# Three attention blocks and a feed-forward layer: a new opening order and banks, later loads issued one by one, value-bias rows computed in two rounds

## The edit

On TensorE, the queries of tile 2 and the values of tile 1 now come ahead of the first turned scores of tile 0; before, they came behind the scores of tile 1. Tile 1's queries go to `ot_bank` and tile 2's keys to `tail_bank`, so `pt_bank` is free of projections and its first user waits for none of them; ScalarE's keys of tiles 1 and 2 now wait for the queries in the same bank. ScalarE takes the values of tile 0 ahead of tile 2's keys, and tile 2's queries ahead of its first exponentials. The values of tile 2 are taken by VectorE, behind the shifts of tile 1; before, ScalarE took them in round 1. The weights of layers 1 and 2 become two loads, and they, the second half of x and the two feed-forward weights are issued behind the scores of given tiles. The value-bias rows were two products in round 3 and one addition in round 4; now one product is in round 2 (added in 4) and one in round 9 (added in 10).

```diff
+BY_DVE = 2
+B_V_AT = (2, 9)
+B_V_ADDED_AT = (4, 10)
...
         def k_at(g):
             if g.n < 3:
-                return [score_banks[:, 0, 0:P], ot_bank[:, 0:P], pt_bank[:, 0:P]][g.n]
+                return [score_banks[:, 0, 0:P], ot_bank[:, 0:P], tail_bank[:, 0:P]][g.n]
             return proj_bank[:, 0:P]
         def q_at(g):
             if g.n < 3:
-                return [score_banks[:, 1, 0:P], pt_bank[:, P:2 * P], tail_bank[:, P:2 * P]][g.n]
+                return [score_banks[:, 1, 0:P], ot_bank[:, P:2 * P], tail_bank[:, P:2 * P]][g.n]
             return proj_bank[:, P:2 * P]
...
+        def wait_values(engine, n):
+
+            if n == BY_DVE:
+                engine.wait_ge(v_by_dve, 1)
+            else:
+                engine.wait_ge(v_ready, n + 1 - (n > BY_DVE))
...
-            sp.dma_start(w_kqv[:, :, :, :].rearrange("p l m d -> p (l m d)"), a["weights"][:, W_KQV:W_O])\
-                .then_inc(w_later_loaded, 16)
+            sp.wait_ge(scored, 3)
+            load_later(1)
+            sp.wait_ge(scored, 4)
             load_x(1)
+            sp.wait_ge(scored, 6)
+            load_later(2)
+            sp.wait_ge(scored, 8)
             sp.dma_start(w_1[:, :], a["weights"][:, W_1:W_2]).then_inc(w_ff_loaded, 16)
+            sp.wait_ge(scored, 10)
             sp.dma_start(w_2[:, :, :].rearrange("p c d -> p (c d)"), a["weights"][:, W_2:W_2 + FF])\
...
             def project_values(g):
                 if g.n == 0:
                     pe.wait_ge(w_v0_loaded, 16)
-                elif g.n == 1:
-                    pe.wait_ge(k_ready, 2)
+                elif g.n < 3:
+                    pe.wait_ge(q_ready, g.n + 1)
...
-            def project_b_v():
+            def project_b_v(n):
 
                 pe.wait_ge(w_out_loaded, 16)
-                pe.wait_ge(shift_ready[0], 4)
-                for n in range(ATTN - 1):
-                    last = nc.tensor.matmul(score_banks[:, 0, 2 * P + n * P:2 * P + (n + 1) * P],
-                                            b_v(n + 1).to_broadcast([P, P]), w_o[:, n, :], start=True, stop=True)
-                last.then_inc(b_v_projected, 1)
+                pe.wait_ge(shift_ready[0], B_V_AT[n] + 1)
+                nc.tensor.matmul(score_banks[:, 0, (n + 2) * P:(n + 3) * P], b_v(n + 1).to_broadcast([P, P]),
+                                 w_o[:, n, :], start=True, stop=True).then_inc(b_v_projected, 1)
...
             score(Tile(0))
             project_keys(Tile(1))
             project_queries(Tile(1))
+            project_values(Tile(0))
             project_keys(Tile(2))
+            project_queries(Tile(2))
+            project_values(Tile(1))
             pe.wait_ge(ident_set, 1)
-            project_values(Tile(0))
             turn_scores(Tile(0), 0)
             score(Tile(1))
-            project_queries(Tile(2))
-            project_values(Tile(1))
             project_values(Tile(2))
             turn_scores(Tile(0), 1)
...
             def take_keys(g):
                 if g.n == 0:
                     act.wait_ge(first_keys, 1)
-                elif g.n == 1:
-                    act.wait_ge(first_keys, 2)
-                elif g.n == 2:
-                    act.wait_ge(first_keys, 3)
+                elif g.n < 3:
+                    act.wait_ge(first_queries, g.n + 1)
...
             take_queries(Tile(1))
-            take_keys(Tile(2))
             take_values(Tile(0), 0)
             take_values(Tile(0), 1)
+            take_keys(Tile(2))
+            take_queries(Tile(2))
             exponentials(Tile(0), 0)
-            take_queries(Tile(2))
             take_values(Tile(1), 0)
             take_values(Tile(1), 1)
...
-                if i == 1:
-                    take_values(Tile(2), 0)
-                    take_values(Tile(2), 1)
...
+            def take_values(g):
+
+                dve.wait_ge(projected, g.n + 1)
+                dve.wait_ge(v_ones, 2)
+                for b in range(2):
+                    for e in range(2):
+                        last = nc.vector.tensor_scalar(head_values(g, b, e), values(g, b, e), 0.0, None, ALU.max)
+                last.then_inc(v_by_dve, 1)
...
                 shift(Tile(i), 1)
+                if i == 1:
+                    take_values(Tile(BY_DVE))
```

More of the change, by code:

```diff
@@ L153, in build @@
         w_v0_loaded = sem("w_v0_loaded")
-        w_later_loaded = sem("w_later_loaded")
+        w_later_loaded = [sem("w_layer1_loaded"), sem("w_layer2_loaded")]
         w_out_loaded = sem("w_out_loaded")
@@ L184, in build @@
         v_ready = sem("v_ready")
+        v_by_dve = sem("v_by_dve")
         k_spread = sem("k_spread")
@@ L316, in load_turned, with load_later @@
                     .then_inc(turned_loaded[n], 16)
+            def load_later(layer):
+                first = W_KQV + (layer - 1) * 3 * D
+                sp.dma_start(w_kqv[:, layer - 1, :, :].rearrange("p m d -> p (m d)"),
+                             a["weights"][:, first:first + 3 * D]).then_inc(w_later_loaded[layer - 1], 16)
             def load_x(n):
@@ L346, in turn_inputs @@
                 wait_normed(pe, g.n - TILES)
-                pe.wait_ge(v_ready, g.n - 1)
+                wait_values(pe, g.n - 2)
                 if g.n > TILES:
@@ L359, in project_keys @@
                     pe.wait_ge(in_copied, g.n - TILES + 1)
-                if g.n == TILES:
-                    pe.wait_ge(w_later_loaded, 16)
+                if g.layer and g.tile == 0:
+                    pe.wait_ge(w_later_loaded[g.layer - 1], 16)
                 if g.n == 1:
@@ L364, in project_keys @@
                 elif g.n >= 3:
-                    pe.wait_ge(v_ready, g.n if g.n > 3 else 1)
+                    wait_values(pe, g.n - 1 if g.n > 3 else 0)
                 last = nc.tensor.matmul(k_at(g), w_of(g, 0), kv_in(g), start=True, stop=True)
-                if g.n < 3:
+                if g.n == 0:
                     last.then_inc(first_keys, 1)
@@ L380, in project_queries @@
                                             start=False, stop=True)
-                if g.n == 0:
+                if g.n < 3:
                     last.then_inc(first_queries, 1)
@@ L419, in turn_scores @@
                     pe.wait_ge(pt_ready[1], g.n)
-                else:
-                    pe.wait_ge(k_ready, 3)
                 for c in range(HP):
@@ L427, in weigh_values @@
             def weigh_values(g):
-                pe.wait_ge(v_ready, max(g.n, 1) + 1)
+                wait_values(pe, max(g.n, 1))
                 if g.n:
@@ L447, in turn_back @@
                 if g.n == 0:
-                    pe.wait_ge(v_ready, 3)
+                    wait_values(pe, 2)
                 else:
@@ L483, in f_turn @@
                 else:
-                    pe.wait_ge(v_ready, G - 1)
+                    wait_values(pe, G - 2)
                     pe.wait_ge(in_copied, G - TILES)
@@ L496, in f_hidden @@
                     pe.wait_ge(w_ff_loaded, 32)
-                    pe.wait_ge(v_ready, G)
+                    wait_values(pe, G - 1)
                 if f == 1:
@@ L573, in _ @@
                 turn_scores(Tile(i), 0)
-                if i == 3:
-                    project_b_v()
+                if i in B_V_AT:
+                    project_b_v(B_V_AT.index(i))
                 score(Tile(i + 1))
@@ L897, in lay_mask, with add_b_v @@
                     .then_inc(mask_laid, 1)
-            def add_b_v():
-                dve.wait_ge(b_v_projected, 1)
+            def add_b_v(n):
+                dve.wait_ge(b_v_projected, n + 1)
                 dve.wait_ge(shifts_added, 1)
-                old = wide[:, R_OUT:R_OUT + ATTN - 1, :].rearrange("p n d -> p (n d)")
-                nc.vector.tensor_tensor(old, score_banks[:, 0, 2 * P:4 * P], old, ALU.add).then_inc(rows_ready, 1)
+                old = wide[:, R_OUT + n, :]
+                nc.vector.tensor_tensor(old, score_banks[:, 0, (n + 2) * P:(n + 3) * P], old, ALU.add)\
+                    .then_inc(rows_ready, 1)
             nc.vector.memset(ot_bank[:, 0:2 * P], 0.0).then_inc(ot_zeroed, 1)
@@ L918, in _ @@
                 maxima(Tile(i))
-                if i == 4:
-                    add_b_v()
+                if i in B_V_ADDED_AT:
+                    add_b_v(B_V_ADDED_AT.index(i))
                 shift(Tile(i), 0)
                 shift(Tile(i), 1)
+                if i == 1:
+                    take_values(Tile(BY_DVE))
                 if exists(i - 2):
@@ L1010, in bias @@
             def bias(g):
-                if g.n == 0:
-                    pool.wait_ge(rows_ready, 1)
+                if g.tile == 0 and g.layer < ATTN - 1:
+                    pool.wait_ge(rows_ready, g.layer + 1)
                 wait_normed(pool, g.n)
```

## The program it belongs to

```python
def reference(x, ctx, mask, ...):
    # layer 0: cross-attention, relu on q, k and v, rows of queries masked, no output projection
    q, k, v = relu(x @ Wq + bq), relu(ctx @ Wk + bk), relu(ctx @ Wv + bv)
    x = layernorm(softmax(where(mask, q @ k.T / sqrt(8), 1e-9)) @ v + x) * gamma + beta
    # then a decoder block on that x
    y = layernorm(x + mha(x, x, sa)) * g1 + b1                # layer 1: self-attention, biases, output projection
    y = layernorm(y + mha(y, ctx, ca)) * g2 + b2              # layer 2: cross-attention, keys and values from ctx
    return layernorm(y + relu(y @ ff_w1 + b_1) @ ff_w2 + b_2) * g3 + b3
```

## Where the time went without the edit

| what | before |
|---|---|
| median of 3 runs | 119.18 us (118.62 to 119.42) |
| the profiled execution, span of the slowest core | 117.7 us (cores: 115.6 to 117.7) |
| TensorE (PE) busy | 109.6 us, 93% |
| VectorE (DVE) busy | 98.6 us, 84% |
| ScalarE (ACT) busy | 93.3 us, 79% |
| GpSimd (POOL) busy | 80.7 us, 69% |
| moved by DMA | 4.38 MB; shares of 0.98 from 10 to 14 us, 0.46 from 14 to 18, 0.02 from 18 to 22 |

### Its profile

One profiled execution on the slowest core, in us unless ns is written; L12 is line 12 of the kernel. 1 busy time (PEld: TensorE's weight loads), 2 busy tenths in 40 slices (PEclk: granted clock), 3 DMA queues, 4 the chain that ended last, 5 costly groups with the idle time before them and its releaser, 6 DMA issues.

```text
span 117.7 us, 4941 instructions; the slowest of 8 cores (115.6 to 117.7 us)
## 1 busy us (share of the span) xinstructions
PE 109.6 (93%) x1796; PEld 90.1 (77%) x1796; DVE 98.6 (84%) x252; ACT 93.3 (79%) x302; POOL 80.7 (69%) x186
## 2 busy tenths in 40 slices
PE   6799988999999999999999999999999999999920
PEld 6667856976778777779877888777898789999920
DVE  5235846989999999999999999999999984977991
ACT  2326688889999999999999999999988868687700
POOL 5208042576888889988979787887878334989661
PEclk9999999999999999999999999999999999999997
DMA  5799940000000000000000000000000000000121
GB/s 67 193 255 271 272 151 4 8 0 6 3 0 8 0 6 0 8 0 6 0 6 0 6 0 6 6 0 6 0 6 3 6 0 6 3 25 22 31 58 45
DMA packets 3833, 4.38 MB, mean 37 GB/s; under 512 B 345, under 2 KB 3042, under 8 KB 3810
## 3 DMA queue, kind: packets, MB, share of 16 engines
q1 hardware_dynamic: 3520, 3.87, 12.3%
q10 hardware_dynamic: 290, 0.21, 0.6%
HBM read 3.55 MB, written 0.52 MB: 35 GB/s over the span
## 4 chain that ended last, share of the span: by engine, by line
PE 75%; POOL 7%; DVE 5%; issue 4%; DMA 3%; ACT 3%; POOLq 1%; SPq 0%; ACTq 0%; DVEq 0%
PE pt_bank L423 19%; PE score_banks L409 13%; PE ot_bank L439 11%; PE proj_bank L366 5%; PE proj_bank L389 4%; PE tail_bank L453 4%; PE proj_bank L374 4%; DMA with_w_q<-first_q 3%; PE ot_bank L463 3%; PE tail_bank L472 3%; PE proj_bank L350 2%; ACT Vx L672 2%; POOL f_rstd L998 2%; PE proj_bank L506 2%; POOL a_rstd L998 1%
## 5 line engine op out<-in xcount | busy, mean ns | idle before, releaser
L989 POOL TENSOR_TENSOR Kx<-KT,own_head 128x256 f32<-128x256 f32 x47 | 28.7, 630 | 18.5 <-ACT KT L649 17.8
L808 DVE TENSOR_REDUCE row_max<-score_banks 128x16 f32<-128x1024 f32 x24 | 29.1, 1211 | 7.3 <-PE score_banks L409 7.1
L816 DVE TENSOR_TENSOR shifted<-score_banks,row_max 128x512 f32<-128x512 f32 x48 | 30.9, 686 | 0.8
L423 PE MATMUL pt_bank<-ident,shifted 128*128 128x128 f32 x192 | 29.5, 276 | 0.6 <-ACT PT L681 0.6
L681 ACT ACTIVATE PT<-pt_bank 128x512 f32<-128x512 f32 x48 | 28.9, 603 | 1.2 <-PE pt_bank L423 1.1
L423 PEld LDWEIGHTS pt_bank<-ident,shifted 128*128 128x128 f32 x192 | 21.7, 141 | 2.2 <-issue 0.9
L672 ACT ACTIVATE Vx<-proj_bank 64x64 f32<-64x64 f32 x88 | 19.6, 223 | 1.0 <-PE proj_bank L393 0.2
L439 PEld LDWEIGHTS ot_bank<-PT,Vx 128*18 128x18 f32 x768 | 11.2, 97 | 8.8 <-issue 8.6
L409 PE MATMUL score_banks<-Kx,QT 32*64 32x256 f32 x384 | 17.0, 409 | 0.1
L439 PE MATMUL ot_bank<-PT,Vx 128*18 128x64 f32 x768 | 15.4, 221 | 0.0
L998 POOL TENSOR_TENSOR a_rstd<-a_var_eps,neg_half 128x1 f32<-128x1 f32 x24 | 13.6, 568 | 2.0
(11 more groups left out here) (123 smaller groups left out, 215.4 us busy)
## 6 DMA issues: line engine op xcount, KB each, us to landing
wide_rows<-wide SPq DMA_DIRECT2D x1, 704.0 KB, 11.2
xcT<-turned SPq DMA_DIRECT2D x1, 512.0 KB, 6.9
state<-x SPq DMA_DIRECT2D x2, 256.0 KB, 10.6
w<-weights SPq DMA_DIRECT2D x2, 256.0 KB, 10.1
out<-state SPq DMA_DIRECT2D x8, 64.0 KB, 1.5
w_kqv<-weights SPq DMA_DIRECT2D x1, 384.0 KB, 11.4
xcT<-turned SPq DMA_DIRECT2D x1, 256.0 KB, 4.8
with_w_k<-first_k ACTq DMA_DIRECT2D x1, 137.0 KB, 2.5
```

Source lines behind the costliest of these rows:

```text
L423: last = nc.tensor.transpose(pt_bank[:, c * P:(c + 1) * P], shifted[:, g.par, h, 2 * c:2 * c + 2, :], ident[:, :])
L808: nc.vector.tensor_reduce(row_max[:, g.par, :, :].rearrange("p g (r h) -> p (g r) h", h=OWN), every, AX.X, ALU.max).then_inc(max_ready, 1)
L816: nc.vector.tensor_tensor(shifted[:, g.par, h, :, :].rearrange("p (r h) k -> p r h k", h=OWN), scores(h), top.to_broadcast([P, 2, OWN, S]) ...
L989: last = nc.gpsimd.tensor_tensor(Kx[:, g.par, b, :, :], keys, own, ALU.mult)
```

## A guess before measuring

TensorE was taken to bound the steady rounds (20.00 of 20.00 us busy), leaving only the first rounds: tile 4's keys at about 17.1 instead of 18.19, plus 0.1 for bias, about 1.2 us of 119.18, gives 117.9 us (117.0 to 119.0).

## Measured

Faster: a run takes 1.3% less time than it did.

The changed kernel takes 117.64 us (median of 4 runs, 117.31 to 117.91) where the kernel before took 119.30 us (median of 4 runs). The ratio is 0.9869, with a 95% interval of 0.9832 to 0.9906: faster by 1.3%; the two medians differ by 1.66 us. The profiled execution took 117.91 us, and its slowest core is core 5.

What follows compares the result with a forecast made beforehand.

Steps and rivals of the forecast that it cites:

- ScalarE's 0.92 us behind tile 4's keys: Between 14 and 18 us, ScalarE's 0.92 us for tile 2's values holds back tile 4's keys (18.19 us); VectorE takes it over.
- Price of the projections moved forward: Opening: tile 2's queries and tile 1's values, moved ahead of tile 1's scores, make these end about 1.0 us later.
- What it wins there should be kept as a shift: Rounds behind the opening: the first rounds' gain, about 1.2 us in all, stays as a shift of everything behind.
- One bias product fewer early, worth 0.1 us: Early rounds: one value-bias product fewer there adds about 0.1 us to the gain.
- Loads off the path: Later loads cost nothing: the DMA share falls to 0.46, then almost nothing, long before layer 1 wants its weights.
- The way to a slower kernel: Opening: moved projections run at the early, slower rate, tile 1's scores come 1.5 to 2 us later; about 119.9 us.

## Afterwards

### Why the prediction was right, and where its steps were off

The prediction was 117.9 us, between 117.0 and 119.0, with 0.5 for faster by over 1%; measured were 117.64 us and 1.3%. The outcome was right, and the main cause is the one that it named, the first rounds. That the time came within 0.3 us of the forecast is in part luck: the opening won 2.39 us where about 1.2 was forecast, above all because the price of the moved projections was put too high, and the rounds behind it gave a net 0.67 back, where nothing was to be lost.

**Main cause.** The opening order and tile 2's values on VectorE together took away TensorE's gap in the first rounds. From the row maxima of tile 1 to those of tile 2 the kernel before took 4.66 us and the changed one 3.48; this stayed at 3.48 us when the values, the loads and the bias rows were each put back alone, so by elimination it belongs to the order, the banks and their waits, which no run put back. The traces show how: before, ScalarE's second half of tile 0's exponentials stood behind tile 2's queries and tile 1's values and came at 14.27 us in the slowest core, and TensorE waited 0.55 us for it (0.54 or 0.55 on all 8 cores); in the changed kernel it came at 13.04. One thing in this is not the order: before, ScalarE took tile 2's queries only when tile 2's values were projected too (`act.wait_ge(projected, 3)`), about 1.0 us after the queries were there; now it waits for the queries alone. No run separates this wait from the order. From tile 2 to 3 it took 4.44 us before and 3.67 after; with only tile 2's values put back on ScalarE it took 4.57 us, and tile 1 to 23 grew by 0.88 us. With only the bias rows put back, tiles 1 to 23 took 78.81 us against 81.00 before the change: the rest of the change is worth 2.19 us, and the bias rows' new place takes 0.47 of that away. What remains is 1.72 us (81.00 less 79.28), close to the 1.66 us of the time.

**ScalarE's 0.92 us behind tile 4's keys: right.** The prediction said that VectorE could take tile 2's values over; by its sum TensorE's keys of tile 4 come about 0.8 us earlier for it. VectorE took them in 0.93 us (core 2 of the changed kernel), and with them put back on ScalarE that round took 0.90 us more.

**Price of the projections moved forward: mis-sized.** Tile 2's queries and tile 1's values were to bring tile 1's scores about 1.0 us later, and tile 2's scores only 0.3 us earlier. In the slowest core of each profiled execution tile 1's scores came 0.32 us later (11.31 against 10.99), and tile 2's 0.84 earlier (14.73 against 15.57). The moved products took 0.78 us there. The queries' pair had been priced at 0.42 us and took 0.22: the longer time is that of the pair that stands directly behind tile 1's scores, not of an early rate, as in the changed kernel tile 2's values, now first behind these scores, show the same 0.42 us (at 11.93). Most of the remaining difference lies in products that were not moved and ran at different lengths in the two cores, such as tile 2's keys (0.53 us before, 0.23 now) and the first turned scores (0.58 and 0.44). And over the 8 cores the median step from tile 0's maxima to tile 1's was 3.72 us before and 3.48 after: before, TensorE stood idle ahead of the first turned scores on seven of them, 0.36 us on five, where the wait for tile 2's keys in `pt_bank` ended last, and 0.64 and 0.72 us on two, where VectorE's shift did; in the changed kernel no core shows such a wait. So on most cores the moved products took up time in which TensorE had waited. The step of 3.48 us is that of maxima, two shifts and scores behind one another, and the steps from tile 0 to 1 and from tile 1 to 2 are now at it.

**"What it wins there should be kept as a shift": wrong.** At tile 5 the change was 2.39 us ahead; by tile 11 it had given 0.94 back. In these rounds the step grew from 3.48 to 3.62 us, because VectorE's residual sum, which reads two operands in SBUF, began 0.26 us behind GpSimd's spread of the keys and took 0.49 us instead of 0.23. VectorE became the limit (from 40 to 60 us it was busy 19.66 us, TensorE 19.83 where it had been 20.00), and its late mean, for which GpSimd waits 0.23 us, makes GpSimd start its row work late, which keeps the distance from round to round. Shown are the collision, with its length, and that starting the sum 0.16 us earlier alone, ahead of the reciprocal, brings the rounds to 3.54 us, which is 0.08 of the 0.14 us lost. That the distance keeps itself up is read from the waits, not isolated: holding the spread back behind the sum gave quick sums in every second round and no shorter rounds.

The Trainium skill's page "SBUF — State Buffer", section "Who interferes with whom", says that a VectorE instruction with two SBUF inputs contends with a GpSimd instruction that reads SBUF, and that the one issued first holds the other off. The trace agrees in which one loses: 0.49 us behind the spread, 0.23 beside it when the sum came first. But by the starts in the traces the border is not at equal starts: over all cores of all eight kernels, a sum that began 0.03 to 0.09 us behind the spread still took 0.23 us, while the spread's pair took 1.30 to 1.36, and one that began 0.11 to 0.32 us behind ended 0.75 to 0.77 us after the spread's start, whenever it had begun. VectorE's product of a PSUM and an SBUF operand took 0.28 us in both kernels with the spread running.

**One bias product fewer early, worth 0.1 us: wrong sign in the whole.** The opening did gain 0.22 us by it (14.48 against 14.70 us from tile 1 to 5), but with both products in round 3 the long rounds are gone (20.84 us from tile 5 to 11 instead of 21.78), and the kernel took 116.64 us. With the first product alone put back in round 3 the rounds stayed at 3.62 us. Before the change and with both products in round 3, the sum was held up once as well (0.47 us in round 5), but the next one began only 0.09 to 0.10 us behind the spread and took 0.23; in the changed kernel the next one began 0.24 us behind and took 0.52. Why both products are needed for this stays open; that the two products hold TensorE, and with it ScalarE's keys and GpSimd's spread, far enough behind VectorE's sum is argued, not shown.

**Loads off the path: right for the rounds.** With the loads issued at the start again, all steps were the same on undisturbed cores. Two cores of that execution showed a hole of 2.57 and 1.75 us in TensorE's stream; whether spacing the loads guards against it is open.

**The way to a slower kernel**, in which tile 1's scores come 1.5 to 2 us late and every round passes it on, did not come about: no step of the changed kernel's first rounds, from tile 1 on, was longer than before except the one from tile 4 to 5, by 0.01 us.

### What to carry to other kernels

In a pipeline of rounds, an advance won in the opening can be lost again if the engines meet in another order afterwards, as here 0.94 of 2.39 us: compare step lengths round by round on one engine, not only the ends. Where VectorE adds two operands from SBUF and GpSimd reads SBUF in the same round, look at which starts first: here rounds of 3.48 us went with a sum just ahead of the spread, and rounds of 3.62 us with one that began 0.26 us behind it. On several cores, take the effect of an edit from the steps of all cores, as the slowest core's opening alone moved the time by more than one edit was worth.

### What the runs showed of the hardware that was not expected

TensorE's pairs of float32 products halved in length within the opening at a moment that differs from core to core: in the changed kernel's core 5, `9.43 0.43` for the bias of tile 0's values and `9.86 0.23` for the next pair, in stretches whose granted clock reads 1.00 on both sides. In the kernel before, core 2, a pair still took 0.43 us at 9.98. In the profiled executions of these two kernels the core on which it came last was the slowest, and so set the time: core 5 with 116.1 us against a median of 114.5 over the cores of the changed kernel, core 2 with 117.7 us against 116.2 before.

A stretch in which TensorE stood still can have a price beyond its length. With the loads issued at the start again, core 5 had a hole of 1.75 us and then a granted clock of 0.61, a mean of its two levels, 1.2 and 2.4 GHz (by stretch: us, then busy time and instructions of PE, PEld, DVE, ACT and POOL, clock, DMA share, GB/s):

```profile
17.40:19.20 1.80, 0.06 (x4) 0.00 (x0) 1.76 (x3) 0.32 (x2) 0.84 (x1) 1.00 0.08 24
19.20:21.00 1.80, 1.79 (x26) 1.69 (x26) 0.58 (x1) 0.58 (x2) 0.00 (x0) 0.61 0.00 0
```

The core's step from tile 3 to 4 took 7.24 us instead of 3.48. Core 2 of the same execution had a longer hole, 2.57 us, at the same place, but its granted clock read 1.00 up to 23 us, and its step took 6.29 us.
